# A two-layer graph kernel on eight cores: which matmul units run whole in fp32, and where the messages live

### What does this kernel compute?

```python
def _L0_gnn_ref(x, evals, evecs, t):            # evecs = adj, 4096 x 4096
    t_eff = jnp.clip(t[0], 1e-08, None)
    x_spec = jnp.einsum('nk,nc->kc', evecs, x)
    coefs = jnp.exp(-evals * t_eff)[:, None]
    return jnp.einsum('nk,kc->nc', evecs, coefs * x_spec)

def _L1_gnn_ref(z, dist_matrix, W, B):          # dist_matrix = adj
    msg = z @ W + B
    sens = jnp.exp(-(1.0 / r - 1.0) ** 2 / (2.0 * 0.5 * 0.5))   # r = dist_matrix
    weights = jnp.where(dist_matrix < 1.0, sens, 0.0)
    return weights @ msg

h = jnp.maximum(_layernorm(x, axis=-1), 0.0)    # x: 4096 x 128
x = x + _L0_gnn_ref(h, L0_gnn_evals, adj, L0_gnn_t)
h = jnp.maximum(_layernorm(x, axis=-1), 0.0)
return x + _L1_gnn_ref(h, adj, L1_gnn_W, L1_gnn_B)
```

### Which lines change?

Whole and split units are dealt out anew. In pass 1 the core's own four tiles (0 to 3) are whole, in place of tile 20; in pass 2 groups 3 and 8 of each chunk, in place of 2, 4, 6, 8 and 10; all message units are whole. Messages are kept in fp32: chunk 0's in `h_whole`, the others in the place of their chunk's `x`, so that the steps `hi` and `lo` of the messages go away. Chunks 0, 1 and 2 have their message units inside chunks 5, 6 and 7 of pass 2 (before: only chunk 0's, inside chunk 7), so that 10 units follow the last diffuse unit and not 14. Weights start at least 10 units apart, not 6, and the last chunk's side steps have new places.

```diff
-MESSAGES_IN = {7: 0}
+MESSAGES_IN = {5: 0, 6: 1, 7: 2}
...
-WHOLE_TILES = (20,)
-WHOLE_GROUPS = (2, 4, 6, 8, 10)
+WHOLE_TILES = (0, 1, 2, 3)
+WHOLE_GROUPS = (3, 8)
...
-    return kind == SPECTRUM and UNITS[u][2] in WHOLE_TILES or kind == DIFFUSE and UNITS[u][2] in WHOLE_GROUPS
+    return kind == MESSAGE or kind == SPECTRUM and UNITS[u][2] in WHOLE_TILES or \
+        kind == DIFFUSE and UNITS[u][2] in WHOLE_GROUPS
...
     if m == LAST:
-        steps = {"copy": u + 5, "turn": u + 1, "add": u + 5, "ln": u + 7, "exp": u + 7, "centre": u + 9,
-                 "turn_h2": u + 7, "relu": u + 12, "msg": u + 9, "bias": u + 13, "hi": END, "lo": END}
-        return {step: u + 5 for step in LN_LAGS} | {step: u + 7 for step in ("nr1", "nr2", "nr3", "rstd", "shift")} | \
-            steps
+        steps = {step: u + 2 for step in ("copy", "add", *LN_LAGS, "centre", "relu", "bias")}
+        return steps | {"turn": u + 1, "turn_h2": u + 6, "msg": u + 7}
...
-WEIGHT_SPACE = 6
+WEIGHT_SPACE = 10
...
-    def messages_of(tensor, m):
-
-        return block_of(tensor, m % MSG_CHUNKS)
...
+    def messages_of(m):
+
+        return h_whole[:, :, :] if m == 0 else block_of(x, m)
...
-                for m in here(TAIL_AT, "hi", u):
-
-                    act.wait_ge(msg_biased, m + 1)
-                    wait_messages_room(act, m)
-                    nc.scalar.activation(messages_of(node_hi, m), rows[:, m % 2], ACT.Copy)\
-                        .then_inc(msg_hi_ready, 1)
...
                     dve.wait_ge(msg_summed, m + 1)
-                    nc.vector.tensor_tensor(rows[:, m % 2],
+                    nc.vector.tensor_tensor(messages_of(m),
                                             ps[:, MSG_BANK, :].rearrange("p (b c) -> p b c", b=BLOCK),
                                             b_sb[:, :].unsqueeze(1).broadcast_to([P, BLOCK, C]),
-                                            ALU.add).then_inc(msg_biased, 1)
-                for m in here(TAIL_AT, "lo", u):
-                    dve.wait_ge(msg_hi_ready, m + 1)
-                    nc.vector.tensor_tensor(messages_of(node_lo, m), rows[:, m % 2],
-                                            messages_of(node_hi, m).bitcast(F32), ALU.subtract).then_inc(msg_ready, 1)
+                                            ALU.add).then_inc(msg_ready, 1)
```

More of the change, by code:

```diff
@@ L40 @@
 LO = 3
-MSG_CHUNKS = 5
 EPS = 1e-5
@@ L129, in split_part, with split_chunks @@
     tiles = [i for i in range(BLOCK) if BLOCK * c + i not in whole]
+    if not tiles:
+        return None
     assert tiles == list(range(tiles[0], tiles[-1] + 1))
     return tiles[0], tiles[-1] + 1
+SPLIT_CHUNKS = [c for c in range(CHUNKS) if split_part(c, WHOLE_TILES)]
+def split_chunks(c):
+    return sum(k < c for k in SPLIT_CHUNKS)
 SPLIT = [u for u in range(END) if not is_whole(u)]
@@ L177, in tail_at @@
                  "nr1": u + 11, "nr2": u + 11, "nr3": u + 12, "rstd": u + 12, "shift": u + 12, "centre": u + 16,
-                 "turn_h2": u + 13, "relu": u + 19, "msg": u + 16, "bias": u + 20, "hi": u + 23, "lo": u + 24}
+                 "turn_h2": u + 13, "relu": u + 19, "msg": u + 16, "bias": u + 20}
         return steps
     steps = {"copy": u + 5, "turn": u + 3, "add": u + 8, "centre": u + 24, "turn_h2": u + 22, "relu": u + 28,
-             "msg": u + 26, "bias": u + 31, "hi": u + 35, "lo": u + 36}
+             "msg": u + 26, "bias": u + 31}
     return {step: u + 9 + lag for step, lag in LN_LAGS.items()} | steps
@@ L324, in build_program @@
     h_ready = sem("h_ready")
+    h_whole_ready = sem("h_whole_ready")
     spec_copied = sem("spec_copied")
@@ L335, in build_program @@
     msg_summed = sem("msg_summed")
-    msg_biased = sem("msg_biased")
-    msg_hi_ready = sem("msg_hi_ready")
     msg_ready = sem("msg_ready")
@@ L362, in build_program @@
     assert len(lo_slots[True]) == LO and max(WHOLE_K) < TILES - UNIT // C
-    assert MSG_CHUNKS * BLOCK + UNIT // C <= TILES - len(WHOLE_TILES)
     def lo_of(u):
@@ L476, in parts_of @@
         return tensor[:, first:first + end - begin, :]
-    def messages_of(tensor, m):
-        return block_of(tensor, m % MSG_CHUNKS)
-    def wait_messages_room(eng, m):
-        if m >= MSG_CHUNKS:
-            eng.wait_ge(unit_used, AT[MESSAGE, m - MSG_CHUNKS, PARTS - 1] + 1)
+    def messages_of(m):
+        return h_whole[:, :, :] if m == 0 else block_of(x, m)
     with ctx, nc.Block() as block:
@@ L564, in _ @@
                     if c >= 2:
-                        act.wait_ge(h_ready, c - 1)
+                        act.wait_ge(h_ready, split_chunks(c - 1))
                     centre(c, block_of(x, c))
@@ L570, in _ @@
                     act.wait_ge(centred, c + 1)
[L571 to L576, removed]
+                    if c not in SPLIT_CHUNKS:
+                        nc.scalar.activation(block_of(h_whole, WHOLE_TILES.index(BLOCK * c) // BLOCK),
+                                             rows[:, c % 2], ACT.Relu).then_inc(h_whole_ready, 1)
+                        continue
+                    nc.scalar.activation(block_of(node_hi, SPLIT_CHUNKS.index(c)), rows[:, c % 2], ACT.Relu)\
                         .then_inc(h_hi_ready, 1)
@@ L608, in _ @@
                     if m >= 2:
-                        act.wait_ge(msg_ready, m - 1)
+                        act.wait_ge(msg_summed, m - 1)
                     nc.scalar.activation(sums_of(m), ps[:, m % 2, :], ACT.Copy).then_inc(acc_copied, 1)
@@ L707, in _ @@
                 for c in here(LN_AT, "h_lo", u):
-                    dve.wait_ge(h_hi_ready, c + 1)
-                    begin, end = split_part(c, WHOLE_TILES)
+                    if c not in SPLIT_CHUNKS:
+                        continue
+                    dve.wait_ge(h_hi_ready, split_chunks(c) + 1)
+                    nth = SPLIT_CHUNKS.index(c)
                     nc.vector.scalar_tensor_tensor(
-                        out=parts_of(node_lo, c, WHOLE_TILES), in0=rows[:, c % 2, begin:end], scalar=0.0,
-                        in1=parts_of(node_hi, c, WHOLE_TILES).bitcast(F32), op0=ALU.max, op1=ALU.subtract).then_inc(h_ready, 1)
+                        out=block_of(node_lo, nth), in0=rows[:, c % 2], scalar=0.0,
+                        in1=block_of(node_hi, nth).bitcast(F32), op0=ALU.max, op1=ALU.subtract).then_inc(h_ready, 1)
                 if u == 9:
@@ L807, in pieces @@
                 first, end = (0, 0), (LAST, BLOCK - 1)
-                return [(MESSAGE_BANK, BLOCK * (a % MSG_CHUNKS) + k, i, (a, k) == first, (a, k) == end)
-                        for i, k in enumerate(tiles)]
+                return [(MESSAGE_BANK, k, i, (a, k) == first, (a, k) == end) for i, k in enumerate(tiles)]
             def unit(u):
@@ L814, in unit @@
                 if kind == SPECTRUM and a == 0 and b % BLOCK == 0:
-                    pe.wait_ge(h_ready, b // BLOCK + 1)
+                    c = b // BLOCK
+                    if c in SPLIT_CHUNKS:
+                        pe.wait_ge(h_ready, split_chunks(c) + 1)
+                    else:
+                        pe.wait_ge(h_whole_ready, c + 1)
                 if kind == DIFFUSE:
@@ L827, in unit @@
                     for bank, tile, i, first, stop in pieces(u):
-                        still = h_whole[:, WHOLE_TILES.index(b), :] if kind == SPECTRUM else \
-                            s_whole[:, PIECES * WHOLE_GROUPS.index(b) + i, :]
+                        if kind == SPECTRUM:
+                            still = h_whole[:, WHOLE_TILES.index(b), :]
+                        elif kind == DIFFUSE:
+                            still = s_whole[:, PIECES * WHOLE_GROUPS.index(b) + i, :]
+                        else:
+                            still = messages_of(a)[:, tile, :]
                         last = nc.tensor.matmul(ps[:, bank, :], still, source(u)[:, i * BANK:(i + 1) * BANK],
@@ L886, in _ @@
                     if m > 0:
-                        pe.wait_ge(msg_biased, m)
+                        pe.wait_ge(msg_ready, m)
                     for i in range(BLOCK):
```

### What did one profiled run look like?

How to read it: one execution, slowest core, us unless ns; L and a number is a source line. 1 busy time by engine, 2 the same in 40 slices (tenths; PEclk the granted TensorE clock), 3 DMA queues, 4 the chain that set the end, 5 groups by cost and what they waited for, 6 DMA issues and landing times.

```text
span 459.8 us, 7420 instructions; the slowest of 8 cores (455.4 to 459.8 us)
## 1 busy us (share of the span) xinstructions
PE 432.9 (94%) x1836; PEld 320.8 (70%) x1836; DVE 373.6 (81%) x538; ACT 358.6 (78%) x462; POOL 0.8 (0%) x8
## 2 busy tenths in 40 slices
PE   3799989989989999999999999999999999999995
PEld 2687666666777777787786686766767676767864
DVE  2699888787788879898887798969998976674993
ACT  4499687578679889899885789879989966476591
POOL 0000000000000000000000000000000000000000
PEclk9899999999999999999999999999999999999999
DMA  7999999999999998879878978999999999990000
GB/s 197 279 341 336 323 298 327 338 311 335 341 337 320 336 337 266 293 251 334 280 234 296 311 248 283 306 325 318 310 364 296 357 323 335 316 352 28 1 1 23
DMA packets 36472, 128.82 MB, mean 280 GB/s; under 512 B 4304, under 2 KB 4560, under 8 KB 36432
## 3 DMA queue, kind: packets, MB, share of 16 engines
q1 hardware_dynamic: 36432, 128.35, 85.1%
HBM read 128.07 MB, written 0.26 MB: 279 GB/s over the span
## 4 chain that ended last, share of the span: by engine, by line
PE 72%; DMA 15%; DVE 6%; issue 3%; ACT 3%; SPq 1%; DVEq 0%; ACTq 0%
PE ps L843 17%; PE ps L837 16%; PE ps L838 16%; PE ps L830 16%; DMA raw<-adj_nat 13%; PE ps L796 2%; PE ps L860 2%; DMA x<-x_in 2%; ACT hi L647 2%; PE ps L889 2%; DVE s_lo L784 1%; DVE s_hi L784 1%; DVE lo_slot L784 1%; SPq L497 1%; DVE bn L661 1%
## 5 line engine op out<-in xcount | busy, mean ns | idle before, releaser
L647 ACT ACTIVATE hi<-raw 128x1024 fp32r<-128x1024 f32 x201 | 206.8, 1052 | 50.4 <-PE ps L843 24.2
L837 PE MATMUL ps<-hi,node_hi 128*128 128x512 f32 x280 | 114.4, 409 | 3.6 <-ACT hi L647 2.6
L838 PE MATMUL ps<-hi,node_lo 128*128 128x512 f32 x280 | 109.8, 392 | 0.0
L784 DVE TENSOR_TENSOR lo_slot<-raw,hi 128x1024 fp32r<-128x1024 f32 x65 | 79.4, 1222 | 11.8 <-ACT hi L647 7.6
L837 PE MATMUL ps<-hi,s_hi 128*128 128x512 f32 x176 | 80.9, 459 | 0.0
L838 PE MATMUL ps<-hi,s_lo 128*128 128x512 f32 x176 | 68.8, 391 | 0.0
L830 PE MATMUL ps<-raw,s_whole 128*128 128x512 f32 x140 | 65.8, 592 | 0.0
L837 PEld LDWEIGHTS ps<-hi,node_hi 128*128 128x128 f32 x280 | 52.9, 189 | 18.4 <-issue 8.2
L838 PEld LDWEIGHTS ps<-hi,node_lo 128*128 128x128 f32 x280 | 52.9, 189 | 11.6 <-issue 1.4
L784 DVE TENSOR_TENSOR s_hi<-raw,hi 128x1024 fp32r<-128x1024 f32 x42 | 51.3, 1222 | 11.5 <-ACT hi L647 9.2
L784 DVE TENSOR_TENSOR s_lo<-raw,hi 128x1024 fp32r<-128x1024 f32 x42 | 51.4, 1223 | 7.8 <-ACT hi L647 3.9
(11 more groups left out here) (78 smaller groups left out, 502.2 us busy)
## 6 DMA issues: line engine op xcount, KB each, us to landing
raw<-adj_nat SPq DMA_DIRECT2D x128, 512.0 KB, 12.8
raw<-adj_t SPq DMA_DIRECT2D x112, 512.0 KB, 7.2
x<-x_in SPq DMA_DIRECT2D x8, 256.0 KB, 11.8
out<-x SPq DMA_DIRECT2D x1, 256.0 KB, 2.1
w_sb<-w_in SPq DMA_DIRECT2D x1, 64.0 KB, 6.7
b_sb<-b_in SPq DMA_DIRECT2D x1, 64.0 KB, 7.5
ev_sb<-evals SPq DMA_DIRECT2D x1, 16.0 KB, 7.4
t_sb<-t_in SPq DMA_DIRECT2D x1, 0.5 KB, 7.1
```

Source lines behind the costliest of these rows:

```text
L647: nc.scalar.activation(hi_of(u), source(u), ACT.Copy).then_inc(hi_done, 1)
L784: nc.vector.tensor_tensor(lo_of(u), source(u), hi_of(u).bitcast(F32), ALU.subtract).then_inc(lo_done, 1)
L837: nc.tensor.matmul(ps[:, bank, :], still_hi[:, tile, :], moving, start=first, stop=False)
L838: nc.tensor.matmul(ps[:, bank, :], still_lo[:, tile, :], moving, start=False, stop=False)
```

### How long did it take before?

| | before |
|---|---|
| time, median of 3 runs | 462.61 us (462.19 to 463.68) |
| the profiled execution, its own time | 461.33 us |
| its span, slowest core (core 5) | 459.8 us; other cores 455.4 to 459.1 |
| granted TensorE clock, core 5 | 0.996 |
| TensorE (PE) busy | 432.9 us, 94% |
| VectorE (DVE) busy | 373.6 us, 81% |
| ScalarE (ACT) busy | 358.6 us, 78% |
| matrix and input transfers | 128.35 MB, 85.1% of the DMA engines' span |

### What happened to the run time?

Change in run time: -0.74%.

The changed kernel takes 459.24 us (median of five runs, 457.71 to 460.6) against 462.61 us (462.19 to 463.68). The ratio is 0.9926, with a 95% interval of 0.9898 to 0.9955: 0.74%, or 3.4 us, faster. The profiled execution took 460.6 us, the longest of the five; its slowest core (core 4) spans 459.1 us, the fastest 451.8 us. So the two profiled spans, 459.8 and 459.1 us, are closer than the medians, and stages have to be compared one by one.

A forecast was written before the change was run, and what follows sets the result against it. Transfers bound the kernel up to about 160 us, then TensorE's work; 462.6 - 1.7 (units on the path) - 2 (end) + 1.5 (stalls) = 460.4 us, range 456.5 to 464.5.

The forecast's parts named there:

- What bounds the kernel: Whole kernel: matrix transfers set the pace up to about 160 us, then TensorE is full until the last 15 us.
- The whole tiles of pass 1: Pass 1: 12 more whole units cost TensorE 4.1 us, mostly hidden in waits for transfers; 1 us counted.
- The end: Last chunk's chain: no low parts of messages to make, a 0.70 us VectorE step that ended a TensorE gap; -2 us.
- VectorE's stalls: Chunks of pass 2: VectorE needs 24.1 us against TensorE's 24.5, nearly even; stalls worth 1.5 us in all.
- The other side: Chunks 1 to 4: VectorE and ScalarE set the pace, stalling TensorE 1.5 us in each; 465 us; slower given 0.20.
- groups: Diffuse units: 24 fewer whole ones, each split unit 0.34 us cheaper on TensorE; -8.2 us.
- messages: Message units: 16 more whole ones on TensorE; +5.4 us.

### Why was the prediction right, and where it was off?

The kernel became 3.4 us faster (459.24 us, ratio 0.9926), where 2.2 us were forecast (460.4 us) and a range of 456.5 to 464.5 us. A unit of the matrix is either whole, multiplied in fp32 as it lies, or split into a high and a low part, which ScalarE and VectorE have to make. The main cause: 24 units of pass 2 that were whole are now split, in a stretch in which TensorE has almost no idle time and a split unit costs it less. With only those 24 made whole again the changed kernel took 466.66 us, 8.0 us more. That pays for the whole messages and the whole tiles, which with the old groups, the old spacing of the weights and the old places of the message units made the kernel 4.6 us slower (466.48 us, where the kernel before took 461.66 us). And it holds only because the weights were moved apart: with these back at 6 units the changed kernel took 462.64 us, 4.4 us more, and nothing was left of the gain.

Point by point:

- **What bounds the kernel: right, but the border lies earlier.** The forecast had transfers set the pace up to about 160 us and TensorE's own work after. After 160 us that is so: from there to 415 us TensorE idled 0.57 us of 255 before. But six more whole units between 128.6 us, the end of the first of pass 1's three segments, and the end of pass 1 cost 1.8 us, most of the 2.2 us that they are at 0.36 us each, so TensorE's work counts there already. A whole unit takes TensorE 1.72 us and a split one 1.36 us in unbroken rows of the trace (the forecast said 1.38), so 24 of them are 8.6 us; measured 8.0 us by the times, and a chunk of pass 2 (16 units) went from 25.47 to 24.40 us, for three units fewer at 0.36. The Trainium skill ("FP8 and Floating Point Precision", TensorE Precision Notes) says that true fp32 takes four passes through the array. An estimate by that page, eight passes for a whole unit's two matmuls against six matmuls of a split one, is 1.33 to 1. The trace comes near, not quite to it: 1.72 to 1.36 us is 1.26 to 1, or 0.215 us for each of eight passes and 0.227 us for each of six matmuls.
- **The whole tiles of pass 1: mis-sized, and covered by something not counted.** The forecast put 1 us of the price of 12 more whole units, 4.1 us, on the path. The six of them in the last two segments alone cost 1.8 us: these segments took 120.64 us, not 118.87, with the old groups and the old spacing. In the changed kernel they still do not take longer than before (118.42 us), since three of the 24 units that are now split stand there (1.1 us, part of the 8.6 above) and weights further apart were worth 0.9 us there, which the forecast had nowhere.
- **The end: right mechanism, too small.** The forecast gave 2 us for the waits that the last chunk's chain caused. From the end of the last chunk's first transposes to the last message unit TensorE took 21.84 us, of which 19.0 was work, so they were 2.8 us. It named one wait, for the last messages' low part (0.83 us). Another, 0.77 us, was for the low part of a message unit, which VectorE had behind the last layernorm's steps. Whole units need neither engine, and TensorE ran 16.8 us there with no gap. The idle time that the forecast pointed at, 5.2 of the last 15 us, was the wrong measure: it is 5.0 us in the changed kernel, as most of it is the last output after TensorE's work is done.
- **VectorE's stalls: the step that failed.** The forecast held VectorE nearly even with TensorE (24.1 against 24.5 us a chunk) and added 1.5 us for stalls. TensorE's idle time from 160 to 415 us went from 0.57 to 0.85 us, 0.3 us more. The count was high: over four chunks VectorE was busy 90.61 of 97.6 us, 22.65 us a chunk, 1.4 us less than forecast. Two parts of that are shown. The forecast started from 22.5 us a chunk, and over four chunks the kernel before had 88.92 us, 22.2 a chunk: 0.3 us. And it added durations of 1.22 us to a busy time, though one such instruction right behind another starts 1.14 us after it (440.60 and 441.74 us in the timeline before): 0.2 us for three. The rest, 0.9 us, was not traced. The Trainium skill ("VectorE: DVE Perf Modes", the TRN2 errata) has (N+151)/0.96 ns for an fp32 add of two tensors, which is 1.224 us for N = 1024; the trace agrees with 1.22 us for one, and such a figure, too, is the duration of one and not the pace of a row.
- **The other side: real, and named.** The forecast's worst case had VectorE and ScalarE as the pace of chunks 1 to 4. They would have been, had the weights stayed 6 units apart: from 287 to 312 us VectorE was then busy 24.47 of 25 us and TensorE 23.58. The forecast gave it 6 us (1.5 us in each of four chunks). The whole came to 4.4 us, of which 2.0 lay in four chunks (1.1 in the first of them, nothing in the fourth) and the rest ahead of them.
- **The place of the message units: not priced.** With four of them back at the end the kernel took 459.52 us, 0.8 us more by the ratios, and the two intervals overlap.

The terms with the measured sizes, from the first segment's end: -8.6 (groups) + 5.8 (messages) + 1.8 (tiles) - 2.8 (end) - 0.9 (weights, pass 1) + 0.3 (stalls) = -4.4 us, which is what the timelines show, 325.55 to 321.12 us. The terms are rounded and partly priced from TensorE's time of a unit, so the exact match is worth little. That the forecast came within 1.2 us of the measured time is in part luck: 0.8 us too little for the tiles and 0.8 us too little for the end cancel each other, and the stalls and the spacing, 2.1 us on the gaining side, are set off in part by the first segment. The kernel as a whole gained 3.4 us. The other 1.0 us lies in the first segment, which ended at 128.6 to 131.2 us in four kernels with the same code of it (128.6 us before); how much of that is the change and how much chance stays open; with the whole tiles moved away from the head the time was the same within the noise (458.46 us, ratio 0.9923).

### What carries over to other kernels?

Where one engine is full, price each form of a unit by that engine alone; then ask of the helpers whether they can feed it, and where in the schedule. The cheap form belongs in the long stretch, and the form that needs no helpers where these are busy with a serial chain, such as the last chunk's. A schedule's spacing and its mix of units are one choice: the same respacing was worth 4.4 us in the new mix and gained nothing in the old (462.8 us, 0.8 us slower).

### What was unexpected of the hardware?

Stages bound by TensorE repeat to within 0.03 us from core to core: from the first chunk's message matmuls to the kernel's last transposes all eight cores took 162.51 to 162.53 us before, and 159.92 to 159.93 us after. Nearly all of the scatter of the spans (451.8 to 459.1 us in the changed kernel) comes from the first segment, where eight cores load at 319 to 331 GB/s each (20 to 160 us): it ended between 126.7 and 135.1 us there. So such stages can be compared by one profile, and the time of the whole only by several runs.
